# Four graph layers on eight cores: the order of the steps on every engine and their PSUM banks, changed together

**Profiler page.** How to read it: one execution, slowest core, us unless ns; L and a number is a source line. 1 busy time by engine, 2 the same in 40 slices (tenths; PEclk the granted TensorE clock), 3 DMA queues, 4 the chain that set the end, 5 groups by cost and what they waited for, 6 DMA issues and landing times. The chain is left out here.

```text
span 189.5 us, 5674 instructions; the slowest of 8 cores (187.1 to 189.5 us)
## 1 busy us (share of the span) xinstructions
PE 181.7 (96%) x1746; PEld 168.1 (89%) x1746; DVE 157.4 (83%) x675; ACT 139.1 (73%) x458; POOL 78.7 (42%) x90
## 2 busy tenths in 40 slices
...
GB/s 143 216 180 203 224 200 190 55 0 3 3 0 9 24 5 0 3 79 4 37 150 96 3 0 55 5 0 5 0 5 0 0 3 61 2 0 61 55 0 111
...
## 3 DMA queue, kind: packets, MB, share of 16 engines
...
## 5 line engine op out<-in xcount | busy, mean ns | idle before, releaser
L789 ACT ACTIVATE te_sb<-te_sb,nmax 128x128 f32<-128x128 f32 x128 | 45.2, 399 | 1.7 <-DVE nmax L1089 1.6
L1089 DVE CUSTOM_DVE_ANT_0 te_sb<-ps,pair_bias_sb 128x128 f32<-128x128 f32 x128 | 28.7, 285 | 1.4 <-PE ps L600 1.2
L733 ACT ACTIVATE e_sb<-leaky_sb,nmax 128x128 f32<-128x128 f32 x48 | 18.8, 395 | 8.8 <-DVE nmax L993 4.6
L1263 POOL TENSOR_TENSOR x<-o_sb,x 128x512 f32<-128x512 f32 (+1 forms) x9 | 10.5, 1166 | 34.2 <-DVE o_sb L1144 30.2
L719 ACT ACTIVATE xhi<-ps 128x512 fp32r<-128x512 f32 (+1 forms) x25 | 14.5, 581 | 8.9 <-PE ps L507 8.9
L611 PE MATMUL ps<-table,te_sb 128*128 128x128 f32 x128 | 18.2, 274 | 0.2 <-DVE o_sb L1144 0.2
L767 ACT ACTIVATE ptm_sb<-ps 128x512 f32<-128x512 f32 (+1 forms) x32 | 16.9, 568 | 1.7 <-PE ps L611 1.6
L921 DVE TENSOR_TENSOR xlo<-ps,xhi 128x512 fp32r<-128x512 f32 (+1 forms) x25 | 16.6, 663 | 1.8 <-ACT xhi L719 1.5
L576 PE MATMUL ps<-fp_sb,pt_sb 128*128 128x256 f32 x64 | 16.4, 387 | 0.3 <-ACT pt_sb L743 0.3
L507 PE MATMUL ps<-table,x 128*128 128x128 f32 x96 | 14.9, 276 | 0.9 <-POOL x L1263 0.8
L611 PEld LDWEIGHTS ps<-table,te_sb 128*128 128x128 f32 x128 | 14.5, 141 | 1.3 <-issue 0.7
...
## 6 DMA issues: line engine op xcount, KB each, us to landing
...
```

The source lines that it names most:

```text
L733: last = act.activation(at(e[n], pair)[:, g, :], at(lk[n], pair)[:, g, :], ACT.Exp, scale=scale, bias=at(nmax[n], pair)[:, g:g + 1], accum ...
L789: last = act.activation(at(te2, pair)[:, j, c, g, :], at(te2, pair)[:, j, c, g, :], ACT.Exp, scale=-1.0, bias=at(nmax2, pair)[:, j, c, g:g ...
L1089: last = dve.tensor_tensor_reduce(at(te2, pair)[:, j, c, g, :], bank_of(f"sc{j}", whole(pair))[:, (c * G + g) * P:(c * G + g + 1) * P], at ...
```

**Old kernel.**

| | before |
|---|---|
| median of three timed runs | 190.64 us |
| fastest timed run | 190.55 us |
| profiled execution, its own time | 191.25 us |
| span of its slowest core (core 4) | 189.5 us |
| spans of the eight cores | 187.1 to 189.5 us |
| TensorE busy | 181.7 us (96%), 1746 matmuls |
| VectorE busy | 157.4 us (83%) |
| ScalarE busy | 139.1 us (73%) |
| GpSimd busy | 78.7 us (42%) |
| granted clock, core 4 | 0.996 |

**Task.**

```python
def gnn0(feats, adj):                      # layers 0 and 3, with weights of their own
    feat_proj = feats @ W.T + b
    q = feat_proj @ q_w + q_b
    k = feat_proj @ k_w + k_b
    masked = q + swapaxes(k, 2, 1) + (1.0 - adj) * -1e9
    masked = where(masked >= 0, masked, 0.01 * masked)
    return softmax(masked, axis=-1) @ feat_proj + feats

def gnn1(x, adj):
    scores = where(adj == 0, -1e18, (x @ Wq + bq) @ swapaxes(x @ Wk + bk, 1, 2) / 16)
    attn = where(adj == 0, 0.0, softmax(scores, axis=2))
    x = x + (attn @ x) @ Wc
    return (x - mean(x)) * rsqrt(var(x) + 1e-5) * gamma + beta

def gnn2(x, adj):                          # 8 heads of 32
    Q, K, V = (heads(x @ W + b) for W, b in ((W_q, b_q), (W_k, b_k), (W_v, b_v)))
    scores = Q @ K.T / sqrt(32) + a[:, None] + c[None, :] + b_g + log(adj + 1e-9)
    return softmax(scores, axis=-1) @ V + x        # a, c: x @ w_g[:256], x @ w_g[256:]

out = gnn3(gnn2(gnn1(gnn0(x, adj), adj), adj), adj)   # gnn3: as gnn0
```

**Change tried.** The five lists of steps get a new order, and the table of banks new numbers. Every step is still there once for each pair, and what a step does and waits for is the same code; only the wait for the earlier user of a bank follows the new lists. Cut to its core (the beginnings and ends of the lists, and some of the banks):

```diff
@@ -67,109 +67,109 @@
 BEGINS = {"sc": ("sc0", "sc1", "sc2", "sc3"), "p0b": ()}
 
 SYNC_ORDER = """
-table:0 w0:0 xt:1 xt:2 adj:0 adj:1 wk1:0 x:0 wq1:0 xt:3 xt:4 x:1 adj:2 w1c:0 w2k:0 adj:3 x:2 w2v:0 w2q:0 rows1:0
-rows2:0 x:3 w3:0 xt:5 x:4 xt:6 xt:7 adj:4 y:0 adj:5 adj:6 x:5 y:1 x:6 x:7 adj:7 y:2 y:3 y:4 y:5 y:6 y:7 y:8
+table:0 w0:0 xt:1 wq1:0 adj:0 adj:1 wk1:0 xt:2 w2q:0 x:0 xt:3 w1c:0 adj:2 x:1 xt:4 adj:3 x:2 w2v:0 w3:0 rows1:0 x:3
+w2k:0 x:4 xt:5 xt:6 rows2:0 adj:4 x:5 xt:7 adj:5 y:0 adj:6 adj:7 x:6 y:1 y:2 x:7 y:3 y:4 y:5 y:6 y:7 y:8
 """
 
 TENSOR_ORDER = """
-warm:0 sp0:0 cst:0 p0:0 p0b:0 sr0:0 kb0:0 p0:1 p0:2 kb0:1 pt0:0 cst1:0 pv0:0 comb:0 pt0:1 xt1:0 kb0:2 p0:3 pv0:1 tt1:0
-xt1:1 xc1:0 s1:0 pt0:2 kb0:3 tt1:1 pt1:0 xc1:1 pv1:0 s1:1 pt0:3 pv0:2 p0:4 pt1:1 xt1:2 pv0:3 pv1:1 tt1:2 xt2:0 sp3:0
-xc1:2 kt2:0 qt2:0 v2:0 xt1:3 cb2:0 s1:2 sc:0 xt2:1 tt1:3 pt1:2 xc1:3 pv1:2 qt2:1 kt2:1 v2:1 s1:3 pt2_3:0 cb2:1 pt2_2:0
-pt2_1:0 pt2_0:0 sc:1 xt2:2 pt1:3 pv2:0 pv1:3 ot2:0 kt2:2 v2:2 xt3:0 qt2:2 cb2:2 p3:0 pt2_2:1 pt2_1:1 kb3:0 pt2_0:1
-kb0:4 pt2_3:1 xt2:3 sc:2 pv2:1 p0:5 ot2:1 pt0:4 v2:3 pt3:0 kt2:3 cb2:3 xt3:1 pv3:0 pv0:4 pt2_3:2 p3:1 xt1:4 pt2_2:2
...
-ot2:4 qt2:6 cb2:6 kt2:6 pt2_0:5 xt3:4 pt2_1:5 sc:6 pt2_2:5 pt2_3:5 pv3:3 xt2:7 p3:4 pv2:5 v2:7 kb3:4 ot2:5 kt2:7 qt2:7
-xt3:5 pt2_2:6 cb2:7 sc:7 pt2_1:6 pt2_3:6 pt2_0:6 p3:5 pt3:4 kb3:5 pv2:6 pv3:4 ot2:6 pt2_1:7 pt2_2:7 pt2_0:7 pt2_3:7
-pt2_1:8 pt2_0:8 pt3:5 pv2:7 xt3:6 pt2_2:8 pt2_3:8 ot2:7 pv3:5 pv2:8 p3:6 ot2:8 kb3:6 xt3:7 xt3:8 p3:7 p3:8 kb3:7 pt3:6
-kb3:8 pv3:6 pt3:7 pt3:8 pv3:7 pv3:8
+warm:0 sp0:0 p0:0 cst:0 p0b:0 sr0:0 kb0:0 p0:1 comb:0 kb0:1 pt0:0 cst1:0 pv0:0 p0:2 xt1:0 pt0:1 p0:3 kb0:2 pv0:1 tt1:0
+xt1:1 xc1:0 kb0:3 s1:0 sp3:0 tt1:1 pt0:2 pt1:0 xc1:1 pv1:0 s1:1 pt0:3 pv0:2 p0:4 pt1:1 xt1:2 pv0:3 pv1:1 xc1:2 xt2:0
+tt1:2 xt1:3 qt2:0 kt2:0 v2:0 s1:2 cb2:0 sc:0 xt2:1 pt1:2 tt1:3 pv1:2 qt2:1 xc1:3 pt2_0:0 s1:3 v2:1 kt2:1 cb2:1 pt2_2:0
+pt2_3:0 xt2:2 pt1:3 sc:1 pt2_1:0 kt2:2 pv2:0 pv1:3 v2:2 ot2:0 qt2:2 cb2:2 pt2_2:1 pt2_0:1 xt3:0 sc:2 pt2_3:1 p3:0
+kb0:4 pt2_1:1 kb3:0 xt2:3 p0:5 pv2:1 v2:3 ot2:1 qt2:3 pt2_3:2 cb2:3 pt2_1:2 pt3:0 pt0:4 xt3:1 pt2_2:2 pv3:0 pv0:4
...
+pv1:7 pt2_1:5 ot2:4 pt2_2:5 cb2:6 qt2:6 pt2_3:5 xt3:4 pt2_0:5 sc:6 pt3:3 pv2:5 pv3:3 xt2:7 p3:4 ot2:5 v2:7 kt2:7 qt2:7
+kb3:4 cb2:7 xt3:5 pt2_0:6 sc:7 pt2_2:6 pt2_3:6 pt2_1:6 pt3:4 p3:5 pv3:4 kb3:5 pv2:6 pt2_1:7 ot2:6 pt2_2:7 pt2_0:7
+pt2_1:8 pt2_3:7 pt2_2:8 pt2_3:8 pt3:5 pt2_0:8 pv2:7 xt3:6 pv3:5 ot2:7 pv2:8 p3:6 ot2:8 kb3:6 xt3:7 xt3:8 p3:7 p3:8
+kb3:7 pt3:6 kb3:8 pv3:6 pt3:7 pt3:8 pv3:7 pv3:8
 """

 SCALAR_ORDER = """
-w0hi:0 hi0:2 sr0c:0 exp0:0 log:0 pt0c:0 log:1 hi0:3 exp0:1 hi0:4 mhi:0 pt0c:1 hi1:0 chi:0 tt1c:0 exp0:2 hi1:1 xc1c:0
-exp1:0 pt1c:0 pt0c:2 whi2:0 tt1c:1 exp0:3 xc1c:1 whi1:0 whi0:0 exp1:1 pt0c:3 pt1c:1 hi1:2 hi0:5 hi2:0 tt1c:2 xc1c:2
-kt2c:0 qt2c:0 whi3:0 hi0:6 hi1:3 exp1:2 hi2:1 exp2_2:0 pt1c:2 exp2_1:0 xc1c:3 exp2_3:0 tt1c:3 qt2c:1 kt2c:1 exp2_0:0
...
-exp3:4 pt2_2c:6 pt2_1c:6 exp2_1:7 pt2_0c:6 pt2_3c:6 exp2_3:7 pt3c:4 exp2_2:7 exp2_1:8 ot2c:6 exp2_0:7 exp2_0:8 exp3:5
-pt2_3c:7 pt2_2c:7 exp2_3:8 exp2_2:8 pt3c:5 ot2c:7 hi3:6 pt2_2c:8 pt2_3c:8 ot2c:8 hi3:7 hi3:8 exp3:6 pt3c:6 exp3:7
-exp3:8 pt3c:7 pt3c:8
+w0hi:0 sr0c:0 log:0 hi0:2 exp0:0 pt0c:0 log:1 mhi:0 hi0:3 exp0:1 hi1:0 pt0c:1 chi:0 hi0:4 hi1:1 tt1c:0 xc1c:0 exp0:2
+exp1:0 whi0:0 tt1c:1 pt0c:2 pt1c:0 exp0:3 xc1c:1 whi2:0 pt0c:3 whi1:0 exp1:1 pt1c:1 hi1:2 hi2:0 whi3:0 tt1c:2 hi1:3
+qt2c:0 hi0:5 kt2c:0 xc1c:2 exp1:2 hi2:1 pt1c:2 exp2_1:0 tt1c:3 exp2_0:0 qt2c:1 exp2_2:0 pt2_0c:0 exp2_3:0 xc1c:3
...
+kt2c:7 qt2c:7 hi3:5 pt2_0c:6 exp3:4 pt2_2c:6 pt2_3c:6 pt3c:4 pt2_1c:6 exp2_3:7 exp2_1:7 exp2_0:7 exp2_2:7 exp2_3:8
+exp2_0:8 ot2c:6 exp2_1:8 exp2_2:8 exp3:5 pt2_3c:7 pt2_2c:7 pt2_3c:8 pt3c:5 pt2_2c:8 ot2c:7 hi3:6 ot2c:8 hi3:7 hi3:8
+exp3:6 pt3c:6 exp3:7 exp3:8 pt3c:7 pt3c:8
 """

 VECTOR_ORDER = """
-ones:0 prods:0 cols0:0 consts:0 w0lo:0 qk0:0 p0c:0 z0:0 max0:0 qk0:1 bkcol:0 p0c:1 z0:1 consts2:0 max0:1 qk0:2 rinv0:0
-x1:0 cols1:0 p0c:2 mlo:0 rinv0:1 lo1:0 z0:2 x1:1 clo:0 max0:2 qk0:3 rinv0:2 row1:0 lo1:1 zm1:0 z0:3 p0c:3 rinv1:0
-max0:3 row1:1 sum1:0 stats1:0 zm1:1 rinv0:3 mean1:0 x1:2 xn1:0 rinv1:1 qk0:4 lo1:2 sum1:1 p0c:4 stats1:1 mean1:1 lo2:0
...
-ac2:6 o2:4 v2c:6 sm2_1:5 xn1:7 bias2:6 sm2_2:5 sm2_0:5 lo3:4 sc3:6 sc1:6 y:3 sc2:6 lo2:7 qk3:4 sc0:6 sm2_1:6 sm2_3:6
-rinv2:5 p3c:4 o2:5 ac2:7 sm2_2:6 z3:4 sm2_0:6 v2c:7 max3:4 rinv2:6 bias2:7 lo3:5 rinv3:4 sc1:7 sc3:7 sc0:7 sc2:7 sc2:8
-sc0:8 sm2_1:7 qk3:5 sc3:8 sc1:8 z3:5 sm2_3:7 max3:5 y:4 o2:6 pt2_1c:7 pt2_0c:7 p3c:5 sm2_0:7 sm2_3:8 pt2_0c:8 sm2_2:7
-pt2_1c:8 sm2_2:8 rinv2:7 rinv3:5 lo3:6 o2:7 y:5 sm2_0:8 sm2_1:8 qk3:6 rinv2:8 o2:8 z3:6 lo3:7 max3:6 lo3:8 qk3:7 p3c:6
-qk3:8 z3:7 max3:7 z3:8 max3:8 rinv3:6 rinv3:7 p3c:7 p3c:8 y:6 rinv3:8 y:7 y:8
+ones:0 prods:0 cols0:0 consts:0 bkcol:0 qk0:0 z0:0 max0:0 w0lo:0 qk0:1 p0c:0 z0:1 p0c:1 rinv0:0 max0:1 x1:0 mlo:0
+qk0:2 rinv0:1 p0c:2 lo1:0 z0:2 cols1:0 qk0:3 x1:1 clo:0 p0c:3 max0:2 lo1:1 row1:0 zm1:0 z0:3 rinv0:2 max0:3 cols3:0
+consts2:0 rinv1:0 row1:1 sum1:0 stats1:0 zm1:1 mean1:0 x1:2 xn1:0 rinv1:1 lo1:2 qk0:4 rinv0:3 p0c:4 sum1:1 x1:3 row1:2
...
+ac2:6 v2c:6 sum1:7 o2:4 stats1:7 mean1:7 bias2:6 sm2_2:5 xn1:7 rinv2:5 lo3:4 sc2:6 sc1:6 sc3:6 sc0:6 lo2:7 y:3 o2:5
+sm2_3:6 qk3:4 sm2_0:6 p3c:4 ac2:7 sm2_2:6 sm2_1:6 v2c:7 rinv2:6 z3:4 bias2:7 max3:4 lo3:5 sc3:7 sc3:8 sc1:7 sc0:7
+rinv3:4 sc0:8 sc2:7 sc2:8 qk3:5 sc1:8 y:4 z3:5 p3c:5 max3:5 pt2_1c:7 o2:6 pt2_0c:7 sm2_1:7 sm2_1:8 sm2_3:7 rinv3:5
+sm2_0:7 pt2_1c:8 pt2_0c:8 sm2_2:7 sm2_0:8 rinv2:7 lo3:6 y:5 o2:7 sm2_3:8 sm2_2:8 qk3:6 rinv2:8 o2:8 z3:6 lo3:7 max3:6
+lo3:8 qk3:7 p3c:6 qk3:8 z3:7 max3:7 z3:8 rinv3:6 max3:8 rinv3:7 p3c:7 p3c:8 y:6 rinv3:8 y:7 y:8
 """

 GPSIMD_ORDER = """
-neg0:0 lo0:2 neg0:1 fills:0 neg1:0 neg1:1 lo0:3 neg0:2 full1:0 neg0:3 mrow1:0 full1:1 scale2q:0 lo0:4 mrow1:1 wlo2:0
...
-full1:7 rstd1:6 gmul1:6 x2:6 rstd1:7 x3:4 gmul1:7 x2:7 x3:5 x3:6 x3:7 x3:8
+neg0:0 fills:0 neg1:0 neg0:1 lo0:2 neg1:1 lo0:3 scale2q:0 neg0:2 full1:0 neg0:3 mrow1:0 full1:1 neg1:2 lo0:4 wlo0:0
...
+full1:7 gmul1:6 x2:6 mrow1:7 x3:4 rstd1:7 gmul1:7 x2:7 x3:5 x3:6 x3:7 x3:8
 """

 BANKS = {
-    "warm": (0,),
-    "comb": (3,),
-    "p0": (4, 0, 6, 1, 0, 2, 5, 5),
-    "pt0": (3, 0, 0, 3, 7, 0, 1, 3),
-    "tt1": (0, 6, 4, 0, 0, 5, 1, 7),
-    "s1": (4, 6, 2, 7, 2, 4, 2, 5),
-    "sc0": (6, 5, 4, 1, 5, 3, 4, 6),
-    "pt2_0": (7, 3, 2, 3, 2, 0, 4, 4, 6),
-    "pv3": (2, 7, 2, 0, 6, 4, 1, 7, 6),
...
+    "warm": (1,),
+    "comb": (0,),
+    "p0": (5, 2, 2, 0, 6, 0, 5, 0),
+    "pt0": (7, 4, 5, 1, 5, 6, 6, 2),
+    "tt1": (2, 2, 5, 6, 7, 2, 4, 2),
+    "s1": (5, 0, 6, 0, 3, 4, 6, 0),
+    "sc0": (1, 6, 3, 0, 2, 0, 2, 0),
+    "pt2_0": (5, 6, 4, 7, 3, 4, 3, 5, 3),
+    "pv3": (4, 2, 4, 3, 3, 4, 1, 3, 7),
...
 }
```

More of the change, by code:

```diff
@@ L76 @@
-xt1:1 xc1:0 s1:0 pt0:2 kb0:3 tt1:1 pt1:0 xc1:1 pv1:0 s1:1 pt0:3 pv0:2 p0:4 pt1:1 xt1:2 pv0:3 pv1:1 tt1:2 xt2:0 sp3:0
-xc1:2 kt2:0 qt2:0 v2:0 xt1:3 cb2:0 s1:2 sc:0 xt2:1 tt1:3 pt1:2 xc1:3 pv1:2 qt2:1 kt2:1 v2:1 s1:3 pt2_3:0 cb2:1 pt2_2:0
-pt2_1:0 pt2_0:0 sc:1 xt2:2 pt1:3 pv2:0 pv1:3 ot2:0 kt2:2 v2:2 xt3:0 qt2:2 cb2:2 p3:0 pt2_2:1 pt2_1:1 kb3:0 pt2_0:1
-kb0:4 pt2_3:1 xt2:3 sc:2 pv2:1 p0:5 ot2:1 pt0:4 v2:3 pt3:0 kt2:3 cb2:3 xt3:1 pv3:0 pv0:4 pt2_3:2 p3:1 xt1:4 pt2_2:2
-kb3:1 pt2_0:2 qt2:3 kb0:5 pt2_1:2 tt1:4 sc:3 pv2:2 pt3:1 pt0:5 xc1:4 ot2:2 pv3:1 pv0:5 s1:4 xt3:2 p0:6 xt1:5 pt1:4
@@ L81 @@
-p3:2 pt2_0:3 pv1:4 pt2_1:3 pt2_3:3 kb3:2 pt2_2:3 tt1:5 kb0:6 pv2:3 xc1:5 pt3:2 ot2:3 s1:5 p0:7 pt0:6 xt3:3 pv3:2 pv0:6
-pt1:5 xt2:4 p3:3 xt1:6 pv1:5 kb3:3 kb0:7 kt2:4 tt1:6 xc1:6 v2:4 pt0:7 s1:6 pv0:7 qt2:4 cb2:4 xt1:7 pt1:6 xt2:5 sc:4
-xc1:7 pv1:6 tt1:7 v2:5 qt2:5 kt2:5 s1:7 cb2:5 pt2_2:4 sc:5 pt2_3:4 pt1:7 pt2_1:4 pt2_0:4 xt2:6 pv1:7 pt3:3 pv2:4 v2:6
-ot2:4 qt2:6 cb2:6 kt2:6 pt2_0:5 xt3:4 pt2_1:5 sc:6 pt2_2:5 pt2_3:5 pv3:3 xt2:7 p3:4 pv2:5 v2:7 kb3:4 ot2:5 kt2:7 qt2:7
-xt3:5 pt2_2:6 cb2:7 sc:7 pt2_1:6 pt2_3:6 pt2_0:6 p3:5 pt3:4 kb3:5 pv2:6 pv3:4 ot2:6 pt2_1:7 pt2_2:7 pt2_0:7 pt2_3:7
@@ new lines @@
+pt2_3:0 xt2:2 pt1:3 sc:1 pt2_1:0 kt2:2 pv2:0 pv1:3 v2:2 ot2:0 qt2:2 cb2:2 pt2_2:1 pt2_0:1 xt3:0 sc:2 pt2_3:1 p3:0
+kb0:4 pt2_1:1 kb3:0 xt2:3 p0:5 pv2:1 v2:3 ot2:1 qt2:3 pt2_3:2 cb2:3 pt2_1:2 pt3:0 pt0:4 xt3:1 pt2_2:2 pv3:0 pv0:4
+kb0:5 p3:1 xt1:4 pt2_0:2 kb3:1 kt2:3 pv2:2 sc:3 pt3:1 tt1:4 ot2:2 pt0:5 pv3:1 pv0:5 p0:6 xt3:2 xt1:5 xc1:4 s1:4 p3:2
+pt2_3:3 pt2_0:3 kb3:2 pt2_2:3 kb0:6 pt1:4 tt1:5 pt2_1:3 pv1:4 xc1:5 pv2:3 pt3:2 pt0:6 s1:5 ot2:3 p0:7 pt1:5 pv0:6
+xt3:3 pv3:2 xt2:4 xt1:6 pv1:5 p3:3 tt1:6 kb0:7 kb3:3 xc1:6 kt2:4 s1:6 qt2:4 pt0:7 v2:4 pt1:6 xt2:5 pv0:7 cb2:4 pv1:6
@@ new lines @@
+sc:4 qt2:5 xt1:7 v2:5 kt2:5 tt1:7 cb2:5 sc:5 pt2_0:4 xc1:7 xt2:6 pt2_2:4 pt2_1:4 s1:7 pt2_3:4 v2:6 kt2:6 pt1:7 pv2:4
+pv1:7 pt2_1:5 ot2:4 pt2_2:5 cb2:6 qt2:6 pt2_3:5 xt3:4 pt2_0:5 sc:6 pt3:3 pv2:5 pv3:3 xt2:7 p3:4 ot2:5 v2:7 kt2:7 qt2:7
+kb3:4 cb2:7 xt3:5 pt2_0:6 sc:7 pt2_2:6 pt2_3:6 pt2_1:6 pt3:4 p3:5 pv3:4 kb3:5 pv2:6 pt2_1:7 ot2:6 pt2_2:7 pt2_0:7
```

(7 more changed lines are left out.)

48 lines of the change are left out of this document (25 added, 23 removed), and 46 rows, old and new, of the table BANKS.

**Effect.** New time over old: 1.0136, so slower.

| | before | changed |
|---|---|---|
| median of six timed runs | 190.66 us | 193.38 us |
| ratio | | 1.0136, 95% interval 1.0117 to 1.0155 |
| profiled execution, its own time | 191.25 us | 193.64 us |
| span of the slowest core | 189.5 us (core 4) | 191.8 us (core 3) |
| spans of the eight cores | 187.1 to 189.5 us | 189.9 to 191.8 us |

What follows compares the result with a forecast made beforehand. TensorE was taken to bound the kernel, VectorE close behind from about 120 us. 190.6 - 0.5 (start) + 0 (middle) + 0.3 (end) = 190.4 us, between 187.0 and 194.0 us.

Steps and rivals of the forecast that it cites:

- the start: First 10 us, where TensorE waits for constants: wq1, comb and the context weight come earlier, 0.5 us won.
- the middle: Between start and last chain, 1.8 us of TensorE gaps: some waits close, others open; counted as nothing, error 2 us.
- the end: Behind 175 us, last chain of layer 3: 5.0 us idle stay, perhaps 0.3 us lost to VectorE steps ahead of o2:6.
- TensorE bounds the kernel, and its busy time stays: Whole kernel: TensorE busy 181.7 of 189.5 us, no instruction added or removed, so only gaps can move.
- the wide range: Whole kernel's time: expected between 187.0 and 194.0 us.
- The rival: TensorE steps put ahead of missing VectorE or ScalarE results, 0.84 us gaps in six of eight pairs: 195.6 us; slower 0.14.

Runs made afterwards that it cites:

- a run with five repairs: The changed kernel with xn1:6, ot2c:6, consts2:0 and hi2:7 moved in their lists and new banks for kb3:4, cb2:7 and pt2_0:6; 192.16 us, ratio 1.0062.

**Why the prediction was wrong.**

**The main cause.** The largest single piece of the way from 190.66 to 193.38 us is one small setup step of VectorE, consts2:0 (four instructions on at most four columns). It went from 14.5 us, where VectorE waits 0.55 us for another engine just before it and 0.22 us a little behind it, to 29.7 us, directly ahead of the steps that free the first pair of layer 1. With that step alone put back to an early place with idle time behind it the kernel took 192.25 us. So this one entry of a list of 296 makes about 1.1 of the 2.7 us (ratios to the kernel before 1.0136 and 1.0075, whose intervals don't overlap; the median core took 1.0 us less). The rest is what the new order loses behind 116 us, 1.9 us in all and 0.5 us of it pinned to a step, less what the new start wins; both are told below. VectorE on the slowest core of the kernel before, and then of the changed one (start, length):

```profile
14.55 0.39 DVE L896 COPY gate_const<-table 128x2 f32<-128x2 f32 x1
14.62 0.33 DVE L897 TENSOR_SCALAR q_bias<-table 128x2 f32<-128x2 f32 x1
```

```profile
29.73 0.57 DVE L895 COPY w_2v<-table 128x4 f32<-128x4 f32 x1
30.21 0.15 DVE L896 COPY gate_const<-table 128x2 f32<-128x2 f32 x1
30.28 1.27 DVE L897 TENSOR_SCALAR q_bias<-table 128x2 f32<-128x2 f32 x1
31.46 0.15 DVE L1013 RECIPROCAL rinv_sb<-rsum 128x2 f32<-128x2 f32 x1
```

The last of its instructions (L897) took 1.27 us on two columns, and 1.24 to 1.27 us on all eight cores. It ended when GpSimd's own instruction did:

```profile
28.98 1.29 POOL L1216 TENSOR_TENSOR xlo<-xt,xhi 128x512 fp32r<-128x512 f32 x1
30.23 1.30 POOL L1194 TENSOR_TENSOR wlo_2q<-w_2q,whi_2q 128x512 fp32r<-128x512 f32 x1
```

Of the 1.8 us from 29.73 to 31.55, some 0.3 us are the step's own work (that is what it took where nothing drew it out) and 1.5 us, it seems, are waiting for GpSimd. The Trainium skill, page "SBUF — State Buffer", section "Who interferes with whom", says that a copy or a tensor_scalar of VectorE can run in a mode that takes a pair of ports shared with GpSimd, that whichever issues first has the pair for the whole instruction, and that the other "fully blocks". No row shows the mode of these instructions; the ends at 31.55 and 31.53 us agree with such a block.

The block alone is not the loss. Put back early, the step was drawn out beside GpSimd on six of eight cores too, its longest instruction to 0.56 to 1.26 us, and these cores were no slower (189.6 to 190.1 us) than the two where it was not (190.2 and 190.4 us): idle time behind it took the delay in. What cost 1.0 us is the step, with its delay, at a place without idle time. Whether it would have cost less at 29.7 us with GpSimd idle was not tried.

Where "late" and "ahead" are said below of TensorE, two kernels are compared at the same sum of work done: every step of TensorE has one price in all of them, the prices are added up along the list, and the times at equal sums are subtracted (the clock of work).

The chain of what ended last, in this stretch of the changed kernel, runs right through it (start, length):

```profile
29.45 0.34 DVE y L829
...
30.36 1.19 DVE q_bias L897
31.55 0.08 DVE rinv_sb L1013
...
32.11 0.80 DVE sum_sb L1048 x2
...
34.13 0.89 ACT e_sb L733 x4
...
35.06 0.44 PE ps L566 x2
```

From the exponentials behind it come the transposes that TensorE stands still for at 35 us (start, length, and the idle time before it):

```profile
35.06 0.44 PE L566 MATMUL ps<-table,e_sb 128*128 128x128 f32 x2 [0.50 <-ACT e_sb L733]
```

Between 27 and 36 us it had fallen 1.0 us behind, measured against the kernel before, and putting the step back took 1.0 us off at 36 us and the same 1.0 us at 182 us: nothing behind absorbed it.

**Point by point.** The forecast, 190.4 us, was the time before less 0.5 us at the start, nothing in the middle, and 0.3 us more at the end. Two terms failed above all, the start and the middle: with only the beginnings of the lists changed the kernel took 0.8 us more, not 0.5 less, and with only what stands behind 116 us changed 1.9 us more, where the forecast had 0.3. From 190.66 us these two give 193.4 us, the time measured.

- *TensorE bounds the kernel, and its busy time stays.* Right: 181.7 us before, 181.6 after; the loss is in the rest of the span, 7.8 against 10.2 us.
- *Start: 0.5 us won, because wq1, comb and the context weight come earlier.* A gain of that size is there: with consts2:0 put back, TensorE is 0.5 to 0.7 us ahead of the kernel before at 53 us, in two kernels. Which of the earlier loads and steps makes it was not tried. The step that failed is that I looked only at what came earlier, not at what VectorE's list now put later. A gain of 0.5 to 0.7 us and a loss of 1.0 us share this stretch.
- *Middle: nothing, with an error of 2 us either way.* This term was put at nothing without a look at any wait of the new lists, and it failed: new orders and banks do open waits there. That 193.38 us lies inside the wide range is due to the margin of 2 us, not to the working. With the old order kept up to 116 us the changed rest cost 1.9 us, half of it before 154 us in the clock of work and half behind. One place is named: ScalarE's list has hi2:7, a copy whose transposes TensorE hadn't done yet, ahead of ot2c:5, a copy whose matmuls were done, and ScalarE idles for 1.73 us before it. With the two exchanged beside consts2:0, 0.5 us more came back. The other 1.4 us or so of these 1.9 us were not pinned to single steps.
- *End: the 5.0 us that TensorE idles in the last chain stay, and 0.3 us are lost to steps that VectorE now takes ahead of o2:6.* The first half held (5.1 us). The second was mis-sized: with only the end of the lists changed, from 154 us on, the kernel took 1.0 us more than before. The lists looked almost alike there, but a copy of ScalarE for which TensorE then waited 1.1 us, and a group of transposes whose new bank wasn't read yet (0.19 us of wait), stood differently; how the 1.0 us divides between them and the rest is open. I had compared the lists' last rows, not the steps between 160 and 172 us.
- *The rival: a gap like the 0.84 us one, where two transposes waited for a ScalarE copy, in six of the eight pairs.* Not the way: the gaps of the changed kernel are many and mostly small. Its longest, 1.1 us of TensorE at 172 us, was halved by moving one copy, and the time stayed the same (193.17 against 193.38 us, and 190.8 us for the median core of both).

What the sum lacked was the other sign of each move: it counted what came earlier and not what went later. The kernel before had only 1.8 us of visible TensorE gaps in its middle, and the loss of consts2:0 at 29.7 us found nothing behind it to hide in.

**What stays open.** With consts2:0 put back and hi2:7 behind ot2c:5, 0.8 us over the kernel before are left (1.2 us for the median core), and since the start had won 0.5 to 0.7 us, some 1.4 us of losses behind 116 us stay without a name. One try there did not help: with xn1:6, a scaling step of VectorE at 136 us, moved two places on, so that it no longer ran beside GpSimd, it took 0.73 instead of 1.47 us, but the kernel took 193.72 us and its median core 0.4 us more. Banks alone were not tried; in a run with five repairs three new banks were among them, and its median core took 189.5 us, against 189.3 us with consts2:0 and hi2:7 alone.
